# Attention phases of a graph network on one core: loading the source index first, storing the gates one turn later

**Profiler page.** How to read it: one execution, slowest core, us unless ns; L and a number is a source line. 1 busy time by engine, 2 the same in 40 slices (tenths; PEclk the granted TensorE clock), 3 DMA queues, 4 the chain that set the end, 5 groups by cost and what they waited for, 6 DMA issues and landing times. The chain is left out here.

```text
span 8245.6 us, 163743 instructions
## 1 busy us (share of the span) xinstructions
PE 6258.0 (76%) x31396; PEld 4445.5 (54%) x31397; DVE 5844.3 (71%) x16890; ACT 4573.5 (55%) x14214; POOL 5376.0 (65%) x5301
## 2 busy tenths in 40 slices
PE   0578888888888758888888888506888888888879
PEld 0445555555555545555555555305666666666668
DVE  4577777777777767777777777786666666666633
ACT  0467777777777547777777787652222222222222
POOL 1277777777777467777777777517777777777721
PEclk9888888888888879889898888758999999999989
DMA  3555655555655545555555555565555555555533
GB/s 63 160 154 174 177 173 172 172 170 173 175 170 159 153 141 154 153 152 155 155 153 154 152 158 150 162 192 157 161 155 161 156 158 156 162 157 158 157 116 108
DMA packets 814276, 1285.12 MB, mean 156 GB/s; under 512 B 458724, under 2 KB 548632, under 8 KB 812634
## 3 DMA queue, kind: packets, MB, share of 16 engines
q0 software_dynamic: 266736, 753.44, 33.4%
q1 hardware_dynamic: 547402, 531.03, 20.0%
q10 hardware_dynamic: 80, 0.02, 0.0%
HBM read 1088.41 MB, written 248.31 MB: 162 GB/s over the span
## 5 line engine op out<-in xcount | busy, mean ns | idle before, releaser
L1197 POOL DMA_INDIRECT attend_G<-table,attend_index x3392 | 3486.5, 1028 | 1276.2 <-issue 838.2
L1246 PE MATMUL attend_psP<-attend_G,attend_hot 128*128 128x260 f32 x6656 | 2334.0, 458 | 219.8 <-DVE attend_hot L1355 111.9
L1336 ACT ACTIVATE attend_G<-attend_G 128x64 f32<-128x64 f32 x9984 | 2447.9, 339 | 6.8
L1742 POOL DMA_INDIRECT messages_G<-h,messages_index x1696 | 1735.0, 1023 | 572.4 <-issue 438.4
L1246 PEld LDWEIGHTS attend_psP<-attend_G,attend_hot 128*128 128x128 f32 x6656 | 1230.3, 214 | 742.9 <-DVE all_acc L1449 305.1
L1449 DVE TENSOR_TENSOR all_acc<-all_acc,attend_psP 128x260 f32 x3120 | 1307.0, 419 | 249.6 <-PE attend_psP L1246 133.6
L1796 PE MATMUL messages_psP<-messages_G,messages_hot 128*128 128x256 f32 x3328 | 881.4, 394 | 97.9 <-DVE all_acc L1895 96.8
L1274 PE MATMUL attend_psH<-attend_V,attend_hidden 128*128 128x256 f32 x3328 | 865.5, 390 | 0.0
L1833 ACT ACTIVATE messages_gate<-messages_psG 128x512 f32<-128x512 f32 x416 | 248.4, 597 | 1090.3 <-PE messages_psG L1788 1090.3
L1788 PE MATMUL messages_psG<-messages_W,messages_hidden 128*128 128x256 f32 x3328 | 846.1, 384 | 0.0
L1895 DVE TENSOR_TENSOR all_acc<-all_acc,messages_psP 128x256 f32 x1664 | 694.8, 418 | 205.7 <-DVE messages_G L1877 85.7
(11 more groups left out here) (254 smaller groups left out, 8107.2 us busy)
## 6 DMA issues: line engine op xcount, KB each, us to landing
attend_local_b<-local_row SPq DMA_DIRECT2D x212, 512.0 KB
gates<-attend_gate SPq DMA_DIRECT2D x212, 512.0 KB
messages_early<-gates SPq DMA_DIRECT2D x212, 512.0 KB
attend_G<-table,attend_index POOLq DMA_INDIRECT x3392
attr<-in_edge_attr_dram SPq DMA_DIRECT2D x96, 512.0 KB, 6.1
attend_rbf<-attr SPq DMA_DIRECT2D x848, 32.0 KB
messages_G<-h,messages_index POOLq DMA_INDIRECT x1696
messages_rbf<-attr SPq DMA_DIRECT2D x848, 32.0 KB
```

The costliest lines, as they stand in the source:

```text
L1197: pool.indirect_dma_start(G[:, p, u, :], None, M.table, bass.IndirectOffsetOnAxis(index[:, p, u:u + 1], 0))\
L1246: pe.matmul(psP[:, u % BANKS, 0:ROW], hot[:, p, u, :], G[:, p, u, :], start=True, stop=True).then_inc(summed, 1)
L1336: ins = act.activation(row, row, ACT.Copy, scale=G[:, p, u, h * HW + D:h * HW + HW])
L1742: pool.indirect_dma_start(G[:, p, u, :], None, M.h3, bass.IndirectOffsetOnAxis(index[:, p, u:u + 1], 0))\
```

**Timings so far.**

- median of three runs: 8252.56 us
- profiled execution, its own time: 8247.37 us
- its span: 8245.6 us
- mean granted TensorE clock: 0.896 of full speed
- PE busy: 6258.0 us (76%)
- VectorE busy: 5844.3 us (71%)
- GpSimd busy: 5376.0 us (65%)
- ScalarE busy: 4573.5 us (55%)
- SyncE's transfers (hardware queue): 531.03 MB, 20.0% of 16 engines' span
- gathers (software queue): 753.44 MB, 33.4%

**Task.**

```python
def gat_conv(h, src, dst, W, al, ar, residual):
    feat = (h @ W).reshape(N, H, D)                       # 4 heads x 64
    el, er = jnp.sum(feat * al, -1), jnp.sum(feat * ar, -1)
    e = leaky_relu(el[src] + er[dst], 0.2)
    ex = jnp.exp(e - segment_max(e, dst)[dst])
    a = ex / segment_sum(ex, dst)[dst]
    rst = segment_sum(feat[src] * a[:, :, None], dst)
    ...
gate = sigmoid(silu(rbf @ W1 + b1) @ W2 + b2)             # rbf: 200000 x 64 attributes
aggr = segment_sum(gate * h[src], dst)
```

**Change tried.** In the attention phases the load of `index` becomes a function of its own. It is issued as soon as the gathers of turn i have landed, ahead of the waits for VectorE's last use of the tables. The gates stored in turn i are those of turn i-1, so SyncE no longer waits in turn i for the gates of that turn; the store (and in attend 1 the copy behind it) follows the loads directly. The array of gates in memory has one more block in front, filled from a cleared buffer in turn 0, and the messages phase reads at an offset of one block. VectorE clears one half of the gate buffer (128x1024) once in each attention phase, and ScalarE waits for that before it starts.

```diff
+            def sources(i, p):
+                sp.dma_start(index[:, p, :], M.src_col[:, bass.ds(i * U, U)]).then_inc(index_up[p], 16)
+
             def tables(i, p):
                 v = i * U
-                sp.dma_start(index[:, p, :], M.src_col[:, bass.ds(v, U)]).then_inc(index_up[p], 16)
...
-            tables(0, 0)
-            tables(1, 1)
+            for p in range(2):
+                sources(p, p)
+            for p in range(2):
+                tables(p, p)
...
                 sp.wait_ge(gathered[p], j * (16 * U) + 16 * U)
+                sources(i + 2, p)
                 sp.wait_ge(shrunk_up, i + 1)
                 sp.wait_ge(hot_up, 4 * i + 4)
                 tables(i + 2, p)
...
                 attributes(i + 2, p)
-                sp.wait_ge(gates_up, 2 * i + 4)
-                sp.dma_start(M.gates[layer - 1][bass.ds(i * P, P), :], gate[:, p, :, :].rearrange("p v f -> p (v f)"))\
-                    .then_inc(gate_stored[p], 16)
+                sp.wait_ge(gates_up, 2 * i + 2)
+                sp.dma_start(M.gates[layer - 1][bass.ds(i * P, P), :], gate[:, 1 - p, :, :].rearrange("p v f -> p (v f)"))\
+                    .then_inc(gate_stored[1 - p], 16)
...
             act.wait_ge(gate_weights_up, 80)
+            act.wait_ge(ready, 1)
             act.sem_inc(gates_up, 2)
-            for p in range(2):
-                act.sem_inc(gate_stored[p], 16)
+            act.sem_inc(gate_stored[0], 16)
...
             dve.memset(back[:, :], -BIG)
+            dve.memset(gate[:, 1, :, :], 0.0)
...
-                    sp.dma_start(early[:, p, n, :, :].rearrange("p v f -> p (v f)"), M.gates[n][bass.ds(i * P, P), :])\
+                    sp.dma_start(early[:, p, n, :, :].rearrange("p v f -> p (v f)"), M.gates[n][bass.ds(i * P + P, P), :])\
```

More of the change, by code:

```diff
@@ L1180, in _ @@
             sp.wait_ge(tiles_up, 32)
+            sp.wait_ge(gates_up, 2 * NI + 2)
+            sp.dma_start(M.gates[layer - 1][NI * P:NI * P + P, :], gate[:, 1, :, :].rearrange("p v f -> p (v f)")).then_inc(gate_stored[1], 16)
             for p in range(2):
-                sp.dma_start(M.gates[layer - 1][(NI + p) * P:(NI + p + 1) * P, :], gate[:, p, :, :].rearrange("p v f -> p (v f)"))\
+                sp.dma_start(M.gates[layer - 1][(NI + p + 1) * P:(NI + p + 2) * P, :], gate[:, p, :, :].rearrange("p v f -> p (v f)"))\
                     .then_inc(gate_stored[p], 16)
@@ L2118, in __init__ @@
         self.attr = self.attr_all[0:S.EB * P, :]
-        self.gates = [dram(f"gates{n}", ((S.NI + 2) * P, QUAD * F)) for n in range(len(EARLY))]
+        self.gates = [dram(f"gates{n}", ((S.NI + 3) * P, QUAD * F)) for n in range(len(EARLY))]
         self.record = [dram(f"record{d}", (S.EB * P, 4), I32) for d in range(2)]
```

**Effect.** Change in run time: +0.25%.

The changed kernel takes 8266.31 us (median of nine runs, 8256.74 to 8276.54), against 8251.90 us for the kernel before in the same comparisons (8235.42 to 8253.62). The ratio of the means of the nine runs is 1.0025, with a 95% interval of 1.0014 to 1.0035: slower by a quarter of a per cent. (The medians alone have 1.0017.) Its profiled execution took 8271.52 us, with a span of 8269.8 us.

The account below looks back on a forecast made before the run. The prediction placed the change at GpSimd's wait for the index, with TensorE waits limiting the gain. It took 8252.6 - 28 (attend 1) + 2 (clearing and ScalarE's later start), about 8227 us, range 8175 to 8262.

Parts of the forecast that it names:

- The gain in attend 1: Attend 1, turns with a copy: of GpSimd's index wait of 0.78 us a turn, 0.3 us saved, about 28 us.
- The index wait comes from the store and the copy ahead of it in the queue, and vanishes: GpSimd in attend 1: index queued behind a 512 KB copy; its wait, 34.5 us in 1000 us, should vanish when issued earlier.
- Most of that wait is slack that turns into a wait for TensorE: GpSimd in attend 1: a good part of the 0.78 us index wait becomes waiting for TensorE, already 1.6 us a turn.
- TensorE hardly waits for gathered rows: TensorE in attend 1: only 2.9 us of waiting for gathered rows in 44 turns, taken as a sign of slack.
- The difference of 0.8 us a turn between the phases: Attend 1 against attend 2: turns of 22.6 and 21.8 us, a gap as large as the index wait.
- the contention of copies that stay: Attend 1, 172 GB/s against 154: the copies remain, and their contention may be the rest of the 0.8 us.
- Clearing the buffer and starting ScalarE later: Both attention phases: clearing the gate buffer and ScalarE's later start cost an estimated one or two microseconds in each phase.
- Attend 2 can give nothing: Attend 2: GpSimd's index wait is only 0.9 us in 1500, so there is nothing to gain.
- the strongest way to a slower kernel: Both phases: one burst delays last gathers 0.3 us a turn, 62 us over 208 turns, 8315 us; chance of slower 0.11.

**Why the prediction was wrong.**

The prediction was 8227 us (8175 to 8262), 25 us less than before; the measured time is 8266.31 us, 14 us more, and above the range. The step that failed is that it put the cost of the store's new place in the turn at nothing, and attend 2 with it at no change; attend 2 lost 33 us. The gain in attend 1, put at 28 us, was mis-sized too, and would have been 73.

The main cause is a transfer that met a register load. TensorE's sequencer, the part that takes its instructions in order and does its register work, loads 16 block numbers once a turn just ahead of the transpose of the gathered rows. The changed kernel issues the 512 KB gate store up to 0.5 us ahead of that load in every second turn, and the load then takes 2.04 us on average in attend 2 where it took 1.11. With the store (and the copy behind it) held back until TensorE's transpose, the load took 1.11 us in all turns and the kernel 8176.05 us, 90 us less. With a second register load of 0.85 us put into every second turn of that kernel, with no store near it, it took 8258.87 us, 83 us more. So the change brings about 78 us and its new order takes back about 90. In attend 2 the length of the load accounts for this, 49 us of stretch for 40 us of time. In attend 1 there were 38 us of stretch for 59 us of time, and the second load, with 44 us, cost 46; what the other 20 us or so of attend 1 are, beyond the 8 us that a repetition moves, is not known; there the copy moves with the store.

Point by point:

- *The index wait comes from the store and the copy ahead of it in the queue, and vanishes.* Right: GpSimd's wait for the index in 1000 us of attend 1 fell from 34.5 us to nothing, and it did so too with the store and the copy moved alone and the index loaded where it had been.
- *Most of that wait is slack that turns into a wait for TensorE; 0.3 us a turn, 28 us, remain as gain.* The first half was right, and more so than the prediction had it: GpSimd's wait for TensorE rose from 71.1 to 102.4 us, and with the early index alone attend 1 gained 0.16 us a turn, 16 us. As the gain of the whole change, though, 28 us was too small. With the store held back it is 73 us in attend 1, 0.70 us a turn, and with the late store alone it is 54.
- *TensorE hardly waits for gathered rows, 2.9 us in 44 turns of attend 1.* This reading misled. It is the idle time of the array just ahead of the transpose; the wait itself is the sequencer's. In attend 1 the sequencer got past it 7.37 us behind the turn's mark (the start of VectorE's one `attend_keep` instruction), in attend 2 6.90 us, and the 16 small matmuls behind it, in attend 2 0.62 us long at the median, took 1.39 us in every second turn of attend 1.
- *The difference of 0.8 us a turn between the phases is the index wait, or the contention of copies that stay.* This step failed on the gain's side. It treated the copies as fixed because their bytes are, but the change also moves them, from 18.9 us behind the mark, when the gathers that end the turn are still to come, to 6.2 us. The last gather of a turn landed 2.80 us after its issue ended in attend 1 before and 2.69 us with the early index alone, but 2.04 us with the late store and copy alone and 1.97 us with the whole change and the store held back; attend 2, which has no copies, had 2.00 us. With it moved the point where the sequencer gets past its wait, 7.37, 7.24, 6.89 and 6.83 us in this order, and the phase's time, 2337.8, 2321.6, 2284.0 and 2264.9 us. In attend 2 the store stood at the same late place without a copy and the landing was short, which points to the copy; a run with the copy alone moved was not made.
- *Clearing the buffer and starting ScalarE later costs one or two microseconds in each phase.* Too small to be seen. The clearing took VectorE 0.91 us. The first turn's mark in attend 1 came at 445.3 us after 441.7, but at 444.8 and 445.6 us in two runs without the clearing, and the stretch from attend 1's last mark to attend 2's first was 234.2 us after 233.4.
- *Attend 2 can give nothing; the strongest way to a slower kernel is that the burst delays the last gathers by 0.3 us a turn.* The forecast of no change in attend 2 is the step that gave the wrong sign: it lost 33 us. The rival had the right place, the burst with the store in it, and for attend 2 nearly the right size, 0.3 us a turn, but the wrong victim, so that the size was luck. The last gathers of attend 2 landed no later (1.97 us after 2.00), and those of attend 1 sooner (2.06 after 2.80). What the burst hit was a register load that the list of costly groups does not show, since sequencer instructions count as no busy time.

The times behind the mark at which TensorE's sequencer gets past its wait for gathered rows line up with the turn's mean length, in attend 2: 6.84 us with the store held back (21.88 us), 6.90 in the kernel before (21.94), 7.07 with a quarter of the store in front (22.00), 7.16 with the second load (22.24) and 7.18 in the changed kernel (22.26). In attend 1 the changed kernel had 7.20 us (22.34) and the kernel before 7.37 us and the longest turns, 22.48 us.

The clock has a part. In each turn TensorE waits some 2.6 us for VectorE's copy of the attributes, and in most turns its granted clock then falls to 1.2 GHz, 3.7 to 6 us behind the mark, so the array is slow just where the sequencer is late. By the Trainium skill, page "TensorE: Matmul & The Clock Gate", section "HAM oscillation — how this bites in real kernels", waits inside a loop make the clock fall again and again; the trace agrees, with a mean granted clock of 0.87 to 0.90 in the attention phases and 0.99 in the messages phase. The means of the changed kernel's stretches, 0.89 and 0.88, are within 0.02 of those before. Over attend 2 TensorE was at 1.2 GHz for 495 us before, 492 with the store held back, 539 in the changed kernel and 540 with the second load, so a part of the loss there may be paid through the clock; the runs do not part the two. The clock is not all of it: in attend 1 the second load came with less time at 1.2 GHz, 456 us after 480, and still cost 46 us. With the early store kept and the register load moved 3.7 us ahead, the load took 1.11 us, but the time fell only to 8234 us, equal to the kernel before beside it (ratio 0.9999), because turns above 24 us with more time at 1.2 GHz became frequent. What brings those on stays open.

**What to carry to other kernels.**

When a transfer is moved, look at what stands at its new place on every engine's sequencer, register loads and register arithmetic included, and not only at waits of the busy engines; the line view of one source line with its min, median and max shows such a load, and a median far from the min says that there are two kinds of turns. A transfer that "stays" has still moved if its place in the queue's order did, and its old place may have cost as much as its new one. Where an engine's sequencer is barely ahead of its array, as here at the 16 small matmuls, time on the sequencer is time of the loop: each stretch of 0.94 us in attend 2 cost about 0.8 us. One wait that holds a large store back until the load is over can be worth more than the reordering itself.

**What the runs showed of the hardware.**

- TensorE's load of 16 registers from on-chip memory takes 1.11 us alone (1102 to 1119 ns in 69 loads of the kernel before) and up to 2.17 us across the transfer of a 512 KB store out of on-chip memory; across 128 KB it took 1.34 to 1.56 us. Loading 12 registers took 0.85 us, and SyncE's load of 4 took 0.47 us.
- Transfers into on-chip memory did not lengthen it: in the kernel before, the last of four blocks of attributes (32 KB each) was issued 0.5 us ahead of the register load on average, and all loads took 1.10 to 1.13 us.
- Two adjoining loads of the same numbers into the same registers are built as one, so a cost that is to be doubled must be used twice.
- A 512 KB copy between two places in memory, issued 18.9 us behind the mark of a 22.5 us turn, went with a landing of the turn's last gather 2.80 us after its issue; moved to 6.7 us together with the store, 2.04 us.
- A loop of two alternating turns can lock: 103 of 104 turns within 22.0 to 22.5 us with a second load of 0.85 us, where most turns of the same loop without it (96 of 104) are spread over 20.9 to 22.8 us.
